# Retention on one Trainium2 core: TensorE's program written out for all tiles in place of a loop of three tiles

## What was changed

The call that writes TensorE's program of the retention is replaced. `pipeline` writes the first and last steps out and puts the steps between into a loop, whose tile number is a register; `unrolled` writes every step of the 64 tiles out, with constants in place of registers. The stages, their order, the slots and the semaphores' increments stay; the programs of the other engines stay loops. Where a stage asks whether the tile's number is a constant (the waits near the ends), it now sees a constant in every tile.

```diff
                 ins.then_inc(s_q, 1)
-            pipeline(pe, TILES, [(4, scores), (3, turn), (0, project), (3, updates), (2, queries), (5, results)], 3, head=0)
+            unrolled(TILES, [(4, scores), (3, turn), (0, project), (3, updates), (2, queries), (5, results)], 3)
```

## What the kernel has to compute

```python
def _L1_attn_ref(x, W_q, W_k, W_v, W_o, gn_weight, gn_bias):
    H, DH = 16, 16
    gammas = 1.0 - 2.0 ** (-5.0 - arange(H))
    q, k, v = x @ W_q.T, x @ W_k.T, x @ W_v.T          # split into 16 heads of 16
    decay = where(i >= j, gammas ** (i - j), 0)
    attn = einsum('bihd,bjhd->bhij', q, k) * decay / sqrt(DH)
    y = einsum('bhij,bjhd->bihd', attn, v)
    yn = (y - mean) / sqrt(var + EPS)                  # per sequence and head
    return (yn * gn_weight + gn_bias) @ W_o.T

x = x + retention(layernorm(x)) * silu(ffn_fp4(layernorm(x)))
```

## Baseline

| | us |
|---|---|
| time, median of 3 executions | 1772.39 |
| lowest and highest | 1771.55, 1775.51 |
| span of the profiled execution | 1773.8 |
| TensorE matmuls busy | 1368.2 (77%) |
| TensorE weight loads busy | 947.5 (53%) |
| VectorE busy | 1388.7 (78%) |
| ScalarE busy | 1252.4 (71%) |
| GpSimd busy | 1218.6 (69%) |

### One profiled run, no edit

One profiled execution on the slowest core, in us unless ns is written; L12 is line 12 of the kernel. 1 busy time (PEld: TensorE's weight loads), 2 busy tenths in 40 slices (PEclk: granted clock), 3 DMA queues, 4 the chain that ended last, 5 costly groups with the idle time before them and its releaser, 6 DMA issues. The chain is left out here.

```text
span 1773.8 us, 63284 instructions
## 1 busy us (share of the span) xinstructions
PE 1368.2 (77%) x21833; PEld 947.5 (53%) x21834; DVE 1388.7 (78%) x3576; ACT 1252.4 (71%) x3382; POOL 1218.6 (69%) x1312
## 2 busy tenths in 40 slices
PE   3549999969899736455534899999997799999857
PEld 2515555545555425344422566666664566666646
DVE  7878877856566479988846999999984688888748
ACT  7818888846666568778837888888753677777745
POOL 6738888733233488777615899999974677787747
PEclk9999999989999977777767999999998999999969
DMA  8627787769999657766643566665643122222239
GB/s 259 226 94 183 206 198 196 198 156 211 206 219 220 183 158 177 199 162 169 167 113 89 115 125 128 126 129 118 123 102 77 45 53 53 52 52 52 53 97 290
DMA packets 495359, 256.31 MB, mean 145 GB/s; under 512 B 359357, under 2 KB 484864, under 8 KB 494720
## 3 DMA queue, kind: packets, MB, share of 16 engines
q1 hardware_dynamic: 482658, 219.11, 51.0%
q0 software_dynamic: 12576, 35.67, 6.7%
HBM read 79.52 MB, written 73.44 MB: 86 GB/s over the span
## 5 line engine op out<-in xcount | busy, mean ns | idle before, releaser
L213 PE MATMUL ps<-all_late,l_xq_T 128*128 128x352 f16 x1536 | 252.5, 316 | 57.3 <-DMA l_xq_T<-l_apart 30.7
L213 PEld LDWEIGHTS ps<-all_late,l_xq_T 128*128 (+1 forms) x1536 | 146.9, 99 | 149.4 <-DVE ffn_h L711 45.9
L213 PE MATMUL ps<-l0moe_W,all_xT_all 128*128 128x16 f16 (+2 forms) x1152 | 190.6, 312 | 32.0 <-ACT all_xT_all L912 22.3
L1455 POOL TENSOR_TENSOR all_late<-experts_se,all_mhalf 128x4 f32<-128x4 f32 (+1 forms) x77 | 76.4, 993 | 159.9 <-DVE experts_se L1564 145.4
L2308 POOL TENSOR_TENSOR all_late<-ret_pm,all_late 128x512 f16<-128x512 f32 x128 | 145.5, 1158 | 20.8 <-ACT all_late L2214 20.8
L213 PEld LDWEIGHTS ps<-l0moe_W,all_xT_all 128*128 128x128 f16 x1152 | 83.6, 100 | 117.0 <-ACT all_xT_all L912 26.0
L619 PE MATMUL ps<-all_late,ffn_hT 128*128 128x256 f16 x1088 | 131.9, 276 | 9.3 <-ACT l_xq_T L683 5.8
L1720 PE MATMUL ps<-l_kvm,both_q 128*128 128x136 f16 x384 | 38.3, 269 | 122.5 <-DVE both_o L1893 112.1
L213 PE MATMUL ps<-moe_E,experts_gT 128*128 x864 | 117.4, 276 | 15.4 <-DMA experts_gT<-slots_dram 10.6
L619 PEld LDWEIGHTS ps<-all_late,ffn_hT 128*128 128x128 f16 x1088 | 106.8, 99 | 29.8 <-issue 8.0
L364 POOL TENSOR_TENSOR ffn_h<-ffn_fq_val,ffn_h 128x704 f16<-128x704 f32 x64 | 97.5, 1523 | 14.9 <-ACT ffn_h L359 14.9
(11 more groups left out here) (301 smaller groups left out, 4697.2 us busy)
## 6 DMA issues: line engine op xcount, KB each, us to landing
rows_dram<-all_late SPq DMA_DIRECT2D x72, 256.0 KB
ret_v<-ret_vpad SPq DMA_DIRECT2D x256, 64.0 KB
front_xin<-x SPq DMA_DIRECT2D x16, 512.0 KB, 4.3
x_dram<-front_x SPq DMA_DIRECT2D x16, 512.0 KB, 5.0
all_late<-x_dram SPq DMA_DIRECT2D x64, 128.0 KB
z_dram<-all_late SPq DMA_DIRECT2D x64, 128.0 KB
both_zin<-z_dram SPq DMA_DIRECT2D x16, 512.0 KB
both_xin<-x SPq DMA_DIRECT2D x16, 512.0 KB
```

The lines of the kernel that those rows point to most:

```text
L213: mm = pe.matmul(out, lhs[a], rhs[b], start=first and n == 0, stop=last and n == 2, skip_group_check=True)
L1455: pool.tensor_tensor(rows[:, n % 4, which, :, 0], se[:, u, which], power[:, which], ALU.pow).then_inc(s_time, 1)
```

## On the chip

Slower: a run takes 6.7% more time than it did.

With TensorE's program written out the kernel takes 1892.54 us (median; 1885.06 to 1893.83) against 1771.97 us: 120.6 us or 6.8% more by the medians; the ratio over all executions is 1.0666 (95% interval 1.0647 to 1.0684). The profiled execution took 1885.06 us, its span is 1883.3 us.

What follows compares the result with a forecast made beforehand. It took TensorE to set the retention's pace, limited by code fetching once written out; 54 tiles at 1.61 or 1.9 us more gave 87 or 103 us, taken as 90 over 1772 us: 1863 us, between 1825 and 1900.

Steps and rivals of the forecast that it cites:

- What the change could save: Gaps of TensorE between tiles of the retention loop: about 0.37 us a tile over 54 tiles, 20 us at most.
- That the stops of the first iteration would go on: TensorE's waits for new code within matmul blocks, 1.31, 0.72 and 1.77 us, recur in written-out tiles: 6.9 us a tile.
- The other side: Stops belong to the retention's start only, fetching then runs ahead and only gaps go: 1752 us; chance of faster 0.08.
- That nothing beside TensorE would hide or add to it: In the retention the other engines wait for TensorE's matmuls and only slow with it; no separate size given.
- The sum: Added time in the retention: 54 tiles at 1.61 us more, 87 us, or at 1.9 us, 103 us; 90 us taken.
- The clock: TensorE's stops might lower its granted clock, adding time beyond the 90 us taken; no separate size given.

## Review

### Why the prediction had the cause right and the size too small

**The main cause.** Written out, TensorE's program of the retention is new code for every tile, and the engine takes it in more slowly than it works it off. The queue of instructions brought 109 packets of 16 KB in the stage where the loop of three tiles needed 16. They came 4.2 us apart (57 in 240 us, in which 7159 matmuls ran), each with some 126 matmuls and their weight loads, which kept TensorE busy for 2.7 us at the loop's rate (4.61 us for a tile of 214). At 214 matmuls a tile this makes 7.17 us a tile where the loop took 4.99. The difference of 2.18 us, in the 54 tiles that the loop had kept past its first iteration, is 118 us; measured were 120.6 us for the kernel and 119.9 us between the first and the last score matmul.

**What the change could save: read rightly, and worthless.** I gave the loop's registers and its jump back 0.37 us a tile, at most 20 us. Those gaps of 0.20 us are indeed gone from the timeline, but in their place TensorE is idle for 1.89 us a tile.

**That the stops of the first iteration would go on: right.** They were 0.7 to 1.8 us long in the loop's first iteration and are 1.0 to 1.6 us in a stretch in the middle of the written-out program, up to 2.3 us elsewhere, and about as many matmuls lie between two of them. The other side, on which fetching runs ahead after a start, did not come. That the amount of code and not the written-out form decides was tested: a loop of six tiles, with registers and jumps as in the loop of three, took 1936.4 us. It was too large to be kept, and brought 60 packets in 240 us where the loop of three brought none.

The Trainium skill, Runtime: NRT & Kernel Launch, section Instruction fetch mechanics, gives TensorE's instruction memory as 128 KiB, or 2048 instructions, refilled in blocks of 16 KiB. This agrees with packets of 16 KB here, with a loop of 642 matmuls and 642 weight loads that is kept, and with one of 1284 and 1284 that is not. The same section of the Trainium skill calls the cost of crossing a block mostly hidden, and names what taken branches cost as a reason why kernels prefer full unrolling where possible. Here the measurement decides otherwise: with some 126 short matmuls to a block the cost was not hidden, and writing the program out cost 120.6 us.

**That nothing beside TensorE would hide or add to it: right.** VectorE's idle time ahead of masking the scores that is put down to the score matmuls rose from 24.5 to 110.7 us: it waited longer, and set no pace.

**The size: the step that failed.** I predicted 1863 us, and 1892.54 were measured, inside my range but with 120.6 us more in place of 90. The sum had 54 tiles at 1.61 us more a tile, from the loop's first iteration (87 us), or 1.9 us, from packets 3.95 us apart (103 us), and I took 90 us. The term measured 2.18 us. Two intervals and one iteration were too small a sample: the packets came 4.2 us apart over 240 us. Even so, the higher of my two sums would have been nearer, since it described the steady state. What sets the interval is open. It is not the transfer itself: at 1.7% of 16 engines' time the 57 packets took 1.1 us each, so the queue moved nothing for most of every interval. In the trace a packet starts at 1514.49 us, TensorE goes on at 1517.21, the next packet starts at 1518.66, and TensorE goes on at 1521.26: the next packet starts only some time after TensorE has gone on. What makes some intervals longer than others is open too. The kernel's own transfers explain little: when those that rearrange the values moved one row in 64, and the share of transfers fell from 15.4% to 0.9%, 240 us brought 60 packets in place of 57, and the one execution took 1880.0 us.

**The clock: a cost expected that no stretch shows.** I kept a lower granted clock as a surcharge. The clock did fall: from 1.00, which is 2.4 GHz, to means of 0.86 to 0.91 over 60 us, so some pieces ran at 1.2 GHz. Behind a stop of 1.75 us that ended at 1375.86 us, for example, the granted clock was 0.51 for 2.1 us, and the next projection took 2.05 us in place of 1.46. Matmuls took 0.68 us a tile longer. But the pace does not follow the clock: with the transfers cut down to one row in 64, 60 us held 1860 matmuls at a clock of 0.91 and 1866 at 0.83. I read this so, and no run tests it alone: what longer matmuls take would else have been spent in waiting for code. Nor was the work in a tile a measure of the time: with 64 of the 214 matmuls of a tile left out, the written-out kernel fell by 115 us to 1777.51 us, and the kernel with the loop by only 40.4 us to 1731.32 us.

### What to carry to other kernels

An engine whose instructions are short can outrun its supply of code: count the instructions of a tile against the packets of the instruction queue, and look for stops that wait for nothing within a block of equal instructions. A loop small enough to be kept costs little (about 1.1 us an iteration of three tiles here, 0.37 us a tile); the one too large to be kept was the worst of the three forms here (1936.4 us for six tiles), since it brought everything in again and waited at each jump. The first pass of a loop, and the steps written out around it, show in the trace of before what written-out code will cost, but the steady state wants more than two intervals.

### What the runs showed of the hardware

The supply of code was nearly the same whatever else ran: 57 packets of 16 KB in 240 us written out, 55 with fewer products, 60 with hardly any transfers, 60 in the loop of six tiles. That is a packet in 4.0 to 4.4 us, about 4 GB/s, while the transfers of the stage as a whole moved 5 to 55 GB/s. A packet's own transfer took only 1.1 us of that (1.7% of 16 engines' time, for 57 packets in 240 us). A jump back to code that was no longer held, in the loop of six tiles, stopped TensorE for 3.55 to 4.04 us, and the jump in the loop of three tiles for about 0.7 us. And a lower clock need not cost time: TensorE's granted clock was 1.00 in the loop of three tiles and 0.83 to 0.91 in the run with everything written out and hardly any transfers, but within that run the matmuls in 60 us stayed within 1.1% of each other.
